# A transformer block on one core: ScalarE's order for turned rows and later pieces, and TensorE's gates of tile 0 ahead of down, gate and up products

### Which function is being tuned?

```python
x = x + 0.5 * ffn(layernorm(x))
x = x + attn(layernorm(x))
x = x + 0.5 * ffn(layernorm(x))

def attn(x):
    q, k, v = split(rms_norm(x) @ w_qkv.T, 3)
    q, k = rms_norm(q), rms_norm(k)
    w = exp(k)
    y = sigmoid(q) * cumsum(w * v) / (cumsum(w) + 1e-6)      # along the tokens
    u, g = split(y @ w_swiglu.T, 2)
    return x + (u * silu(g)) @ w_out.T

def ffn(h):                     # 4 heads, 128 keys, top 8 of 8 x 8, 2048 experts
    q = (h @ w_queries.T).reshape(b, t, 2, 4, 32)
    sim = einsum('btphn,hkpn->pbthk', q, keys)
    sx, ix = top_k(sim[0], 8); sy, iy = top_k(sim[1], 8)
    scores, pos = top_k(all pairs sx + sy, 8)
    indices = (ix * 128 + iy at pos)      # jnp clamps what is past the last of the 2048 experts
    ew = silu(h . down_embed[indices]) * softmax(scores)
    experts = sum(ew * up_embed[indices])
    return (silu(h @ w_gate.T) * (h @ w_up.T)) @ w_down.T + experts
```

### What was edited?

TensorE: in each slot the gates of tile 0 are made directly after the similarities of tile 2, ahead of the down products of tile 1 and of attention's gate and up products; before, they came after both. ScalarE: the copy of attention's turned rows (`take_y`) comes ahead of that of the residual; the statistics for attention are cut in two, with the second half behind the copy of the gates that are lent to GpSimd; `mix_rows` gives its second half, which rescales the rows of `x`, to the next slot (`gain_rows`); the mean squares of queries and keys go from the end of a slot into the next slot, behind attention's silu; and the last step on the queries (`finish_queries`) goes from the stretch of exponentials into the slot after. GpSimd waits for the pairs of VectorE ahead of the scales for attention; VectorE looks up four indices ahead of the pair sums instead of behind them.

```diff
--- before.py
+++ after.py
@@ -559,11 +559,10 @@
                 if nxt:
                     sims(n + 1, 2, 1 - odd)
                 if cur:
+                    gates(n, 0)
                     experts_down(n, 1, odd)
                 for m in mixed(n, 4):
                     gate_and_up(m)
-                if cur:
-                    gates(n, 0)
                 if nxt:
                     sims(n + 1, 3, 1 - odd)
 
@@ -703,13 +702,15 @@
                     act.activation(xn[:, t, :], x_all[:, order[n][1] * TPB + t, :], ACT.Identity, scale=rstd[:, t:t + 1],
                                    bias=shift[:, t:t + 1]).then_inc(xn_d, 1)
 
-            def mix_statistics(m):
+            def mix_sums(m):
                 act.wait_ge(res_d, order.index((0, m)) + 1)
                 wait(act, r12_d, 2 * m)
                 wait(act, shift_d, m)
                 for t in range(TPB):
                     act.activation(scaled[:, t, :], x_all[:, m * TPB + t, :], ACT.Identity, scale=-1.0 / P,
                                    accum_out=mix_centre[:, t:t + 1]).then_inc(mcentre_d, 1)
+
+            def mix_squares(m):
                 for t in range(TPB):
                     act.wait_ge(mcentre_d, TPB * m + t + 1)
                     act.activation(unused[:, t, :], scaled[:, t, :], ACT.Square, scale=-1.0 * P,
@@ -725,6 +726,11 @@
                 for t in range(TPB):
                     act.activation(z_buf[:, t, :], x_all[:, m * TPB + t, :], ACT.Identity, scale=r12[:, 1, t:t + 1],
                                    bias=shift_12[:, 1, t:t + 1]).then_inc(z_d, 1)
+
+            def gain_rows(m):
+                act.wait_ge(r12_d, 2 * m + 2)
+                act.wait_ge(shift_d, m + 1)
+                act.wait_ge(z_d, TPB * m + TPB)
                 for t in range(TPB):
                     xv = x_all[:, m * TPB + t, :]
                     act.activation(xv, xv, ACT.Identity, scale=gain_x[:, t:t + 1],
@@ -768,6 +774,9 @@
                 for t in range(TPB):
                     e_q = q_exp[:, buf, t, :]
                     act.activation(e_q, e_q, ACT.Exp, scale=rqk[:, t:t + 1]).then_inc(eq_d, 1)
+
+            def finish_queries(m):
+                buf = m % 4
                 act.wait_ge(eq_d, 5 * m + 4)
                 act.activation(flat(q_exp[:, buf]), flat(q_exp[:, buf]), ACT.Copy, bias=1.0).then_inc(eq_d, 1)
 
@@ -795,16 +804,21 @@
                     act.copy(down[:, 0, :], down_stage).then_inc(whi, 1)
                     act.copy(wgu[:, 0, :], gu_stage).then_inc(whi, 1)
 
+                for m in mixed(n, 4):
+                    take_y(m)
                 if n >= 1:
                     take_residual(n - 1)
-                for m in mixed(n, 4):
-                    take_y(m)
                 if nxt:
                     take_sims(n + 1, 2)
                 if cur:
                     take_down(n, 1)
                 for m in mixed(n, 4):
                     take_gate(m)
+                for m in mixed(n, 2):
+                    finish_queries(m)
+                for m in mixed(n, 1):
+                    mean_squares(m)
+                    gain_rows(m)
                 if cur:
                     lend_gate(n, 1)
                 if second and n > -2:
@@ -817,9 +831,11 @@
                 if cur:
                     take_down(n, 2)
                 for m in mixed(n, 0):
-                    mix_statistics(m)
+                    mix_sums(m)
                 if cur:
                     lend_gate(n, 2)
+                for m in mixed(n, 0):
+                    mix_squares(m)
                 if second and n > -2:
                     normalise(n + 2)
 
@@ -851,8 +867,6 @@
                     store_twice(n + 1, 1 - odd)
                 for m in mixed(n, 0):
                     take_qkv(m)
-                for m in mixed(n, 0):
-                    mean_squares(m)
 
             rows_there(0)
             statistics(0)
@@ -988,6 +1002,8 @@
                 if cur:
                     pool.wait_ge(hot_d, 4 * n + 4)
                     weigh_lent(n, 2)
+                if nxt:
+                    pool.wait_ge(tail_d, at(n + 1, "pairs_b"))
                 for m in mixed(n, 0):
                     mix_scales(m)
                 for m in mixed(n, 1):
@@ -1267,8 +1283,9 @@
                 if cur:
                     weigh(n, 2, 0)
                 if nxt:
+                    best_there(n + 1, 3)
+                    where_x(n + 1, 3)
                     pairs(n + 1)
-                    where_x(n + 1, 3)
                     for h in range(H):
                         where_y(n + 1, 3, h)
                     pairs_there(n + 1)
```

### Where does the old version spend its time?

The page is one execution under the profiler, slowest core; times in us unless marked ns, Lnnn a source line. Parts: engine busy times, 40 slices in busy tenths (PEclk is TensorE's granted clock), DMA queues, the critical chain, the costliest instruction groups (busy, mean ns, idle before and its releaser), DMA issues. The chain is left out here.

```text
span 1603.8 us, 53439 instructions
## 1 busy us (share of the span) xinstructions
PE 1505.8 (94%) x20960; PEld 1335.3 (83%) x20960; DVE 1519.2 (95%) x5932; ACT 1146.2 (71%) x3028; POOL 572.4 (36%) x423
## 2 busy tenths in 40 slices
PE   2999999999999999999999899999999999999998
PEld 1788888988889878888888888789878988778897
DVE  5999899999999999999999999999999999999994
ACT  5578878876887778677768777787778665556642
POOL 3222245433343532364225433333532354221222
PEclk8999999999999999999999999999999999999999
DMA  5111101111101111011110111101111011110011
GB/s 183 28 29 28 28 5 26 29 28 28 28 3 29 28 35 28 3 35 28 35 28 2 35 29 35 28 2 35 28 35 35 3 35 35 35 35 20 22 33 38
DMA packets 26155, 48.51 MB, mean 30 GB/s; under 512 B 4529, under 2 KB 5681, under 8 KB 25777
## 3 DMA queue, kind: packets, MB, share of 16 engines
q1 hardware_dynamic: 25904, 45.11, 10.9%
HBM read 7.34 MB, written 4.19 MB: 7 GB/s over the span
## 5 line engine op out<-in xcount | busy, mean ns | idle before, releaser
L548 PE MATMUL acc<-upw,sg 128*128 128x128 f32 x4096 | 485.3, 277 | 0.0
L548 PEld LDWEIGHTS acc<-upw,sg 128*128 128x128 f32 x4096 | 470.6, 192 | 2.6
L507 PE MATMUL stream<-xs,down 128*128 128x128 f16 x2048 | 362.2, 223 | 35.2 <-ACT flipped L737 20.6
L630 ACT ACTIVATE sg<-stream 128x512 f32<-128x512 f32 x512 | 302.6, 597 | 96.1 <-PE stream L509 72.5
L508 PE MATMUL stream<-xs,down 128*128 128x128 f16 x2048 | 361.9, 223 | 0.0
L509 PE MATMUL stream<-xs,down 128*128 128x128 f16 x2048 | 361.7, 223 | 0.0
L966 POOL TENSOR_TENSOR x_all<-x_all,x_t 128x512 f32<-128x512 f32 x32 | 40.7, 1273 | 739.0 <-DVE hot_b L1174 725.1
L535 PEld LDWEIGHTS gate<-vbd,hot_b 128*128 128x128 f16 x8192 | 256.9, 98 | 51.3 <-DMA vbd<-vw 37.2
L1174 DVE TENSOR_TENSOR hot_b<-iota_b,b 128x4096 f16<-128x4096 f16 x128 | 297.6, 2348 | 0.0
L535 PE MATMUL gate<-vbd,hot_b 128*128 128x64 f16 x8192 | 265.7, 194 | 27.9 <-DMA vbd<-vw 18.8
L1182 DVE TENSOR_TENSOR sg<-sg,gate 128x1024 f32<-128x1024 f32 x192 | 232.0, 1216 | 40.0 <-PE gate L535 40.0
(11 more groups left out here) (143 smaller groups left out, 2824.9 us busy)
## 6 DMA issues: line engine op xcount, KB each, us to landing
vbd<-vw SPq DMA_DIRECT2D x128, 192.0 KB, 3.6
vbd<-vw SPq DMA_DIRECT2D x128, 64.0 KB, 2.0
out<-x_all SPq DMA_DIRECT2D x16, 256.0 KB, 2.1
x_all<-x SPq DMA_DIRECT2D x1, 3584.0 KB, 12.5
sg<-down_t SPq DMA_DIRECT2D x1, 1024.0 KB, 7.4
x_all<-x SPq DMA_DIRECT2D x1, 512.0 KB, 3.9
sg<-w_gu_t SPq DMA_DIRECT2D x1, 256.0 KB, 5.3
w_qkv<-w_qkv_t SPq DMA_DIRECT2D x1, 192.0 KB, 3.6
```

Source lines behind the costliest of these rows:

```text
L507: pe.matmul(o, down[:, 0, e], xs[:, odd, 0, tok], start=True, stop=False)
L548: pe.matmul(acc[:, t, :], sg[:, t % 2, a, :], upw[:, a, :], start=(a == 0), stop=False)
L630: act.activation(sg[:, t % 2, 4 * j:4 * j + 4, :].rearrange("p a t -> p (a t)"), bank(f"down {t}", m, j), ACT.Silu).then_inc(dn_out, 1)
```

### How fast was the old version?

| what | before |
|---|---|
| median of 3 runs | 1608.11 us (1603.97 to 1608.97) |
| profiled execution, its own time | 1605.9 us |
| span of the profile | 1603.8 us |
| PE (TensorE matmul) busy | 1505.8 us (94%) |
| DVE (VectorE) busy | 1519.2 us (95%) |
| ACT (ScalarE) busy | 1146.2 us (71%) |
| POOL (GpSimd) busy | 572.4 us (36%) |

### What happened to the run time?

New time over old: 1.0061, so slower.

The changed kernel takes 1615.71 us (median of 5 runs, 1615.42 to 1617.52) against 1608.11 us before: ratio 1.0061, 95% interval 1.0039 to 1.0083. It is slower by some 0.6%, not faster.

The account below looks back on a forecast made before the run. The prediction took VectorE, busy 95% of the span, as the bound. Gains of 0.3 to 1 us in each of sixteen slots, 5 to 16 us, less about 2 us at the end, gave about 9 us: 1599 us, range 1578 to 1618.

Parts of the forecast that it names:

- VectorE paces the kernel, and its wait for the gates goes away in sixteen slots: VectorE, busy 95% of the span, waits repeatedly only for TensorE's gates: 40.0 us, about 27 us in sixteen attention-output slots.
- The reorder turns that wait into one for attention's up product, and gains 0.3 us a slot: In attention-output slots, gates first let VectorE start the up product at 794.5 instead of 794.8, some 0.3 us gained.
- the hold by the DMA: At TensorE's gates: put first, they are held by the DMA of the weights, which already costs 37.2 us.
- ScalarE's new order gives TensorE its waits for turned rows back, together 0.3 to 1 us a slot: TensorE's waits for turned rows, 26.1 and 18.3 us, nearly go; estimate 0.3 to 1 us in each of sixteen slots.
- The two parts add up: In sixteen slots, TensorE's reorder and ScalarE's new order together give 5 to 16 us, before the loss at the end.
- The end loses about 2 us to the DMA: At the end TensorE can no longer make down products while it waits for the weights' DMA: about 2 us lost.
- The way to slower: Slots without attention output: TensorE idles, stream banks held; 1 us in each of twenty, 1628 us at worst; slower 0.23.
- Half of its 20 us: Half of the loss of 1 us in each of twenty slots without attention output, given as 1617 us.
- ScalarE's pieces holding the stream banks: In slots without attention output, ScalarE's pieces, moved before its copy of the lent gates, hold the stream banks.

### Why was the prediction wrong?

The main cause: TensorE's new order puts the gates, whose inputs aren't there yet, ahead of down products that are ready, and TensorE idles. Put into the kernel before by itself, it cost 30 us (1635.89 against 1605.83 us, timed side by side); on top of ScalarE's new order it cost 52 us (1615.71 us against 1563.59 us with TensorE's old order and the rest of the change). ScalarE's new order alone made the kernel 43 us faster (1562.83 against 1606.19 us). GpSimd's wait and VectorE's earlier look-ups are worth nothing that shows (1563.59 against 1562.83 us). The prediction had 1599 us, a gain of about 9 us.

- *VectorE paces the kernel, and its wait for the gates goes away in sixteen slots.* Right that it goes: none of these waits is left before the last block. But the 27.6 us lay in thirteen of the slots with an attention output and in three without one; the last three with one had no such wait to lose. Nor was it VectorE's only repeated wait: 9.3 us in 14 cases were for ScalarE.
- *The reorder turns that wait into one for attention's up product, and gains 0.3 us a slot.* Right in kind: the new wait is 42.8 us in those sixteen slots. The gain is the step that failed. Its sum was read from one slot, where the similarities end 6.0 us after VectorE begins the one-hot weights, and let the gates start at once. In the kernel before they end at 5.8 us or later in five of the sixteen slots, and at 4.4 us or sooner in the other eleven. But the gates need two tables, which in nearly every slot let them start 4.8 us after that beginning: the DMA of the weights lands at 4.6 to 4.7 us, and VectorE ends the second table at 4.7 us. Where the similarities end sooner, TensorE idles: in the changed kernel in fifteen of the sixteen slots, 1.2 to 2.4 us in most and 4.6 to 5.4 us in the last three, while 2.5 us of down products that need neither table stand behind. The prediction named the hold by the DMA, but its sum put this idle time at nothing, but for 2 us at the end. With the gates put behind the down products but still ahead of the up product, the wait for the up product fell from 42.8 to 5.0 us and the kernel took 1569.51 us. With the reorder alone, six of the sixteen slots did gain 0.2 to 1.2 us; the other ten lost 1.1 to 4.0 us.
- *ScalarE's new order gives TensorE its waits for turned rows back, together 0.3 to 1 us a slot.* The waits did go (weight loads: 44.4 to 6.5 us), but the size was wrong: alone the part is worth 43 us. VectorE's waits for gates fall from 40.0 to 20.3 us, and its own busy time from 1519.2 to 1498.7 us, which the prediction took as fixed. The first pair sum, which took 1339 ns on the mean before, takes 760 ns. In both kernels a pair sum that begins while GpSimd multiplies the lent gates (2.37 us) ends 0.28 us after that product. The Trainium skill, page "SBUF — State Buffer", section "Who interferes with whom", says that a VectorE operation with two SBUF inputs and a GpSimd operation that reads SBUF block each other; these 0.28 us behind the end, in 29 of 32 pair sums, agree with it. No run takes GpSimd's product away.
- *The two parts add up.* They don't: -43 and +30 us would give about 1595 us, near the forecast, as two wrong sizes nearly cancel; the measured time is 21 us above that. That 1599 us was only 17 us off is luck. The sooner TensorE is done with the similarities, the longer the new order makes it stand before the same tables: the wait of its weight loads there rose from 37.2 to 70.1 us with the reorder alone and to 81.7 us with the whole change.
- *The end loses about 2 us to the DMA.* Too small: the last three slots with an attention output lost 10.2 us. Before, TensorE had made its down, gate and up products while the tables were made and moved.
- *The clock* was not in the sum. In slots where TensorE had idled 2.3 us or more, the granted clock then fell from 1.00 to 0.50 in some; 64 gate products took up to 3.57 instead of 2.03 us, and VectorE's wait was 3.3 to 4.1 instead of 1.81 us. The Trainium skill, page "TensorE: Matmul & The Clock Gate", part 1, says that an idle TensorE falls to half its clock; one such slot of this trace agrees (0.50 behind 2.40 us of idling), another does not: it stayed at 1.00 behind 2.42 us. With extra products in the idle time several of these slots waited 1.81 us again, and slot 17, one of them, kept 1.00, but the total didn't fall (1619.06 us), as the products came too late in other slots and the clock fell elsewhere. Its share of the loss isn't settled. Of VectorE's wait for the up product it is at most about 14 us, an estimate from these rows: sixteen waits of 1.81 us are 29.0 us, and 42.8 us were measured.
- *The way to slower* named TensorE's idling with the down products behind it, which is what happened, but put it into twenty slots without an attention output. There are sixteen of these, and the whole change left them 2.5 us shorter in all; the slots with an output grew by 14.4 us. (Half of its 20 us gives 1618, not 1617 us.) It also had ScalarE's pieces holding the stream banks. That is not the main cause: with those pieces in place and TensorE's old order the kernel took 1563.59 us.

### What carries over to other kernels?

An order of work on an engine is judged by when its inputs land: to move work that waits for its inputs ahead of work that is ready turns the latter's time into idle time, whatever the engine downstream asks for first. A sum for many slots should not be read from one of them: here the one that was read had its inputs ready when TensorE came to them, and eleven of the sixteen had not. Two changes that both free the same engine don't add up when one of them pins it to its inputs; estimate them together, from the time at which these are there. And busy time of the pacing engine isn't fixed: another engine's schedule can lengthen its operations.

### What did the runs show of the hardware?

An idle stretch of about 2.4 us on TensorE left the granted clock at 1.00 in one slot (2.42 us) and was followed by 0.50 in others (2.33 and 2.40 us); the idle time of that one stretch alone didn't tell which. The four transfers of the one-hot weights for tile 0 (64 KB each) landed 2.0 us after their issue (the median of 128). Where a wait needs two inputs that come within 0.1 us of each other, the profile can name the wrong one: it put the wait down to this DMA, while in 26 slots the gates began 0.10 us after VectorE had ended the other table. And a VectorE sum of two 128x256 f32 tiles, 0.41 to 0.43 us without it, took up to 2.37 us in the kernel before when it began under a 2.37 us product of GpSimd, and ended 0.28 us after that.
